# An adaptive-norm attention and expert block: the down projection in plain float32

## The chip, the cores and the metric

The kernel runs on one core of a Trainium2 chip. The metric is the device time of one launch in microseconds, as a median over runs.

## The reference, cut to what matters

One block with attention and a mixture of eight experts; 16 sequences of 256 tokens, 128 features, all in float32. The change lies in the second half:

```python
mod = (_silu(L0_c) @ L0_wmod).reshape(B, 6, 1, -1)         # sa, ca, ga, sb, cb, gb
h = _layernorm(x) * (1 + ca) + sa
x = x + ga * attention(h)                                  # gated linear attention, 128 x 128 weights
h = _layernorm(x) * (1 + cb) + sb
# experts: D = 128, H = 256, E = 8, the two best of eight by softmax(h @ Wg)
h1 = relu(einsum('ebsd,edh->ebsh', masked_h, W1) + b1)
y = einsum('ebsh,ehd->ebsd', h1, W2) + b2                  # the down projection
out = sum(y * scores, axis=0)
x = x + gb * out
```

The kernel computes all eight experts for every token, weights each hidden activation with the token's score (zero for experts not chosen), and adds the eight down projections in one accumulator.

## The kernel before, in words

The 4096 tokens are cut into 8 groups of 512. Features lie on the partitions, so one tile is 128 x 512. A round works on three groups at once: the *front* of the next group (first norm, projections to queries, keys, values and gate), the *attention* of the present one (a diagonal product, seven `level` products that double their reach, `cross`, `mix`, then norm, output product, residual, second norm, routing), and the *experts* of the one before. There are ten rounds: one of the front alone, one of front and attention, three passes of a hardware loop with two full rounds each, one without a front, and a last one of experts alone. The diagonal step (`diag`) stands at a round's start.

The order of the work is written by hand. `ORDER` (with `FIRST_ORDER` and `LAST_ORDER` for the second and the last round) is one list of steps; every engine walks the same list and issues its own part of each step, in that order, each with its own semaphore waits. An engine is a strict queue: a step that waits holds up what stands behind it on that engine.

One expert takes these steps. `up`: TensorE makes two halves of 128 hidden units in `hid_ps`. `relu`: ScalarE writes `hid`. `spread`: TensorE copies the expert's score to all partitions of `spread_ps`. `weigh`: VectorE multiplies `hid` by it into `weighted` (two buffers). `round`: ScalarE copies `weighted` into `w_hid_hi`, of type float32r. `rest`: GpSimd and VectorE subtract that from `weighted`, a half each, into `w_hid_lo`. `down`: TensorE multiplies in three float32r products (high by high, low by high, high by low; for `up` this is `split_product`) for each half, and adds all to `sum_ps`. Weights `W1` and `W2` are cut in the same way at the start, `W2` by ScalarE (`w2_hi`) and GpSimd (`w2_lo`, in the round without experts). After eight experts `final` (ScalarE) applies the gate, `back` turns the tile, `add` makes the residual sum.

On VectorE the second and third norms scale in four instructions each (`on` for the attention output, `x2n` for the second norm of the block, `xn` for the first); their transposes are TensorE's steps `norm2`, `norm3` and `norm1`. GpSimd makes the reciprocal deviations and the gated output weights `wog`. Other products (`diag`, `level`, `cross`, `mix`, `out`, `route`) multiply plain float32, at most 128 columns wide.

Of the kernel before, what the change touches and what calls it, by code (L numbers as in the profile page):

```python
# [21 lines left out]
EXPERTS = {"up", "relu", "turn", "bias", "spread", "weigh", "round", "rest", "down", "final", "back", "add"}  # L22
ORDER = [
    ("diag", 0), ("wog", 0), ("up", 0), ("level", 1), ("relu", 0), ("turn", 0), ("up", 1), ("relu", 1),
    ("spread", 0), ("weigh", 0), ("round", 0), ("level", 2), ("up", 2), ("relu", 2), ("spread", 1),
    ("weigh", 1), ("bias", 0), ("level", 3), ("round", 1), ("rest", 0), ("up", 3), ("spread", 2), ("rest", 1),
    ("level", 4), ("relu", 3), ("weigh", 2), ("up", 4), ("down", 0), ("relu", 4), ("stats1", 0),
    ("spread", 3), ("level", 5), ("weigh", 3), ("down", 1), ("round", 2), ("round", 3), ("level", 6),
    ("rest", 2), ("up", 5), ("rest", 3), ("level", 7), ("down", 2), ("spread", 4), ("relu", 5), ("cross", 0),
    ("norm1", 0), ("weigh", 4), ("mix", 0), ("spread", 5), ("weigh", 5), ("up", 6), ("relu", 6), ("down", 3),  # L30
    ("up", 7), ("round", 4), ("round", 5), ("spread", 6), ("norm2", 0), ("relu", 7), ("rest", 4), ("keys", 0),
    ("rest", 5), ("weigh", 6), ("out", 0), ("queries", 0), ("spread", 7), ("down", 4), ("weigh", 7),
    ("down", 5), ("round", 6), ("round", 7), ("vgate", 0), ("vgate", 1), ("rest", 6), ("down", 6),
    ("norm3", 0), ("rest", 7), ("decays", 0), ("down", 7), ("h2_lo", 0), ("final", 0), ("route", 0),
    ("back", 0), ("add", 0),
# [11 lines left out]
    ("weigh", 0), ("relu", 2), ("spread", 1), ("weigh", 1), ("round", 0), ("up", 3), ("spread", 2),  # L47
    ("relu", 3), ("rest", 0), ("up", 4), ("down", 0), ("weigh", 2), ("round", 1), ("spread", 3), ("relu", 4),
    ("rest", 1), ("weigh", 3), ("down", 1), ("spread", 4), ("round", 2), ("up", 5), ("rest", 2), ("weigh", 4),
    ("round", 3), ("down", 2), ("relu", 5), ("round", 4), ("spread", 5), ("rest", 3), ("up", 6), ("down", 3),  # L50
    ("weigh", 5), ("rest", 4), ("relu", 6), ("round", 5), ("spread", 6), ("up", 7), ("down", 4), ("weigh", 6),
    ("spread", 7), ("rest", 5), ("relu", 7), ("down", 5), ("weigh", 7), ("round", 6), ("round", 7),
    ("rest", 6), ("rest", 7), ("down", 6), ("down", 7), ("final", 0), ("back", 0), ("add", 0),
# [3 lines left out]
def adaln_block_kernel(nc, x, wq, wk, wv, wo, wg1, wg2, norm_w, Wg, W1, b1, W2, b2, c, wmod, out):  # L57
# [28 lines left out]
    with ExitStack() as ctx:  # L86
        def sb(name, shape, dt=F32):
            return ctx.enter_context(nc.sbuf_tensor(name, shape, dt))
# [4 lines left out]
        def sems(name, n):  # L93
# [31 lines left out]
        w2_hi, w2_lo = sb("w2_hi", [P, E, HH, D], F32R), sb("w2_lo", [P, E, HH, D], F32R)  # L125
# [31 lines left out]
        hid, weighted = sb("hid", [P, 2, HH, GROUP]), sb("weighted", [P, 2, HH, GROUP])  # L157
        w_hid_hi, w_hid_lo = (sb(n, [P, 2, HH, GROUP], F32R) for n in ("w_hid_hi", "w_hid_lo"))
# [14 lines left out]
            ["memsets", "ident", "mask0", "mask1", "mask2", "mask3", "mask4", "masks", "w1_lo", "w2_lo"])}  # L173
        ACT_SETUP = {name: n + 1 for n, name in enumerate(
            ["cond_sigmoid", "w_in_hi", "w1_hi", "b2_hi", "w2_hi"] + [f"gates{i}" for i in range(B // 4)])}
# [23 lines left out]
        up_ps, hid_ready, rest_ready = sems("up_ps", HH), sems("hid_ready", HH), sems("rest_ready", HH)  # L199
        spread_done, weighted_ready, rounded, down_done = map(sem, (  # L200
            "spread_done", "weighted_ready", "rounded", "down_done"))
# [92 lines left out]
        def _(pool):  # L294
# [33 lines left out]
            def one_round(g, par, front, attention, experts):  # L328
                ahead, now, before, older = done(g + 1), done(g), done(g - 1), done(g - 2)
                for step, i in steps(front, attention, experts):  # L330
# [21 lines left out]
                    elif step == "mix":  # L352
                        inverse_deviation(1, now)
                    elif step == "out":
                        inverse_deviation(2, now)
                    elif step == "norm3" and isinstance(g, int) and g == 0:
                        pool.wait_ge(setup_act, ACT_SETUP["w2_hi"])
                        pool.tensor_tensor(w2_lo[:], w2_sb[:], w2_hi[:].bitcast(F32),
                                           ALU.subtract).then_inc(setup_pool, 1)
                    elif step == "rest":  # L360
                        pool.wait_ge(rounded, expert_count(i, before))
                        pool.tensor_tensor(w_hid_lo[:, i % 2, 0], weighted[:, i % 2, 0], w_hid_hi[:, i % 2, 0].bitcast(F32),  # L362
                                           ALU.subtract).then_inc(rest_ready[0], 1)
# [3 lines left out]
            start_ahead(pool, [eps_added[0], eps_added[1], eps_added[2], *rstd_ready, hT_lo_ready, wog_ready],  # L367
                        [rest_ready[0]])
# [3 lines left out]
        def _(act):  # L372
# [3 lines left out]
                        [*hid_ready, rounded])  # L376
# [12 lines left out]
            def one_round(g, par, front, attention, experts):  # L389
                ahead, now, before, older = done(g + 1), done(g), done(g - 1), done(g - 2)  # L390
                for step, i in steps(front, attention, experts):
# [71 lines left out]
                    elif step == "round":  # L463
                        act.wait_ge(weighted_ready, expert_count(i, before))
# [22 lines left out]
        def _(dve):  # L487
# [463 lines left out]
```

## Time and profile before

| | |
|---|---|
| median of 3 runs | 455.11 us (454.3 to 455.4) |
| profiled execution, first to last instruction | 450.7 us |
| what lies around it, against the median | 4.4 us |
| mean granted TensorE clock in it | 0.920 |
| TensorE busy | 377.6 us (84%) |
| VectorE busy | 357.6 us (79%) |
| ScalarE busy | 229.2 us (51%) |
| GpSimd busy | 153.9 us (34%) |

PE is TensorE's matmul, PEld its weight load, DVE is VectorE, ACT ScalarE, POOL GpSimd. Times of the trace are in us from the span's start; Lnnn is a line of the kernel, where L734 is the helper that records nearly all matmuls and L765 that of the transposes, so matmuls are told apart by their tiles (`out<-in`, with buffer numbers and suffixes left out). Busy time of TensorE holds modelled ends that lie over the next start; starts are what can be trusted. A granted clock of 1.00 is 2.4 GHz, one of 0.50 is 1.2 GHz.

### The profile page before, as it was taken

The page shows a single profiled execution, that of the slowest core. Times are in us where ns is not written, and L with a number is a line of the kernel's source. Part 1 is how long each engine was busy: PE and PEld are TensorE (multiplying, and loading weights), DVE is VectorE, ACT ScalarE, POOL GpSimd, SP SyncE. Part 2 cuts the span into 40 slices and gives each one's busy share as a digit, 9 for nine tenths or more (in the row PEclk, how much of TensorE's full clock was granted, in tenths as well). Part 3 has the DMA queues.
Part 4 walks back from the last instruction along what each step waited for, and adds up shares of the span by engine and source line. Part 5 has one row for each costly group of instructions (what it writes and reads, how often), then busy time and mean ns, then how long its engine had stood idle before and what let it go on. Part 6 is the DMA issues. An engine that isn't in the chain of part 4 may idle for free.

```text
span 450.7 us, 6444 instructions
## 1 busy us (share of the span) xinstructions
PE 377.6 (84%) x1961; PEld 307.3 (68%) x1961; DVE 357.6 (79%) x832; ACT 229.2 (51%) x386; POOL 153.9 (34%) x152
## 2 busy tenths in 40 slices
PE   4647779997999885997999886998999889977894
PEld 3536669776777664776777675876787678755672
DVE  3583366989999894889999894988999899797583
ACT  1521234575556553475556453475556556444672
POOL 2450250454035321354035331353125432233252
PEclk9975666999999897999999897998999899989999
DMA  7200000000000001000100001000010000000000
GB/s 212 94 0 1 0 24 2 0 2 0 24 24 2 1 1 49 0 0 0 31 16 0 1 0 49 0 0 0 12 35 0 0 1 23 1 0 1 25 1 23
DMA packets 11451, 7.40 MB, mean 16 GB/s; under 512 B 744, under 2 KB 10784, under 8 KB 11424
## 3 DMA queue, kind: packets, MB, share of 16 engines
q1 hardware_dynamic: 11280, 6.72, 5.0%
q10 hardware_dynamic: 144, 0.39, 0.2%
q8 instruction: 8, 0.13, 0.1%
q14 instruction: 19, 0.16, 0.1%
HBM read 5.01 MB, written 2.10 MB: 16 GB/s over the span
## 4 chain that ended last, share of the span: by engine, by line
PE 39%; DVE 37%; issue 11%; POOL 7%; ACT 4%; DVEq 1%; POOLq 0%; ACTq 0%
PE sum_ps L734 8%; PE pC L734 8%; PE hid_ps L734 6%; DVE x2n L555 5%; PE pA L734 5%; POOL w_hid_lo L362 5%; DVE qk L667 4%; DVE w_hid_lo L719 3%; DVE weighted L714 3%; PE pB L734 3%; PE pD L734 2%; DVE stat L543 2%; PE spread_ps L734 2%; DVE decay L562 2%; POOL rstd L326 2%
## 5 line engine op out<-in xcount | busy, mean ns | idle before, releaser
L362 POOL TENSOR_TENSOR w_hid_lo<-weighted,w_hid_hi 128x512 fp32r<-128x512 f32 x64 | 91.0, 1430 | 148.0 <-ACT w_hid_hi L466 147.8
L461 ACT ACTIVATE hid<-hid_ps,b1T 128x512 f32<-128x512 f32 x128 | 83.1, 682 | 38.0 <-DVE weighted L714 25.4
L466 ACT ACTIVATE w_hid_hi<-weighted 128x1024 fp32r<-128x1024 f32 x64 | 67.1, 1060 | 46.3 <-DVE weighted L714 31.3
L714 DVE TENSOR_TENSOR weighted<-hid,spread_ps 128x1024 f32<-128x1024 f32 x64 | 77.6, 1212 | 11.1 <-PE spread_ps L734 7.4
L719 DVE TENSOR_TENSOR w_hid_lo<-weighted,w_hid_hi 128x512 fp32r<-128x512 f32 x64 | 61.9, 994 | 2.4 <-ACT w_hid_hi L466 2.3
L734 PE MATMUL sum_ps<-w_hid_hi,w_hi 128*128 128x512 f32 x128 | 53.8, 421 | 5.7 <-DVE w_hid_lo L719 2.9
L734 PE MATMUL hid_ps<-h_hi,w_hi 128*128 128x512 f32 x128 | 56.2, 439 | 0.9 <-ACT hid L461 0.8
L734 PE MATMUL hid_ps<-h_hi,w_lo 128*128 128x512 f32 x128 | 51.8, 405 | 0.0
L734 PE MATMUL hid_ps<-h_lo,w_hi 128*128 128x512 f32 x128 | 51.7, 404 | 0.0
L734 PE MATMUL sum_ps<-w_hid_hi,w_lo 128*128 128x512 f32 x128 | 51.1, 399 | 0.0
L734 PE MATMUL sum_ps<-w_hid_lo,w_hi 128*128 128x512 f32 x128 | 51.1, 399 | 0.0
L667 DVE TENSOR_TENSOR qk<-qk,decay 128x512 f32<-128x512 f32 x48 | 36.2, 754 | 11.2 <-PE pC L734 6.5
L324 POOL TENSOR_TENSOR var_eps<-mean_var,eps 128x4 f32<-128x4 f32 x24 | 4.8, 199 | 90.3 <-DVE mean_var L549 90.0
L734 PEld LDWEIGHTS sum_ps<-w_hid_hi,w_hi 128*128 128x128 f32 x128 | 24.6, 192 | 15.8 <-POOL w_hid_lo L362 8.1
L734 PE MATMUL spread_ps<-sT,pick 72*128 72x512 f32 x64 | 27.8, 434 | 4.2 <-DVE weighted L714 3.5
L734 PEld LDWEIGHTS hid_ps<-h_hi,w_hi 128*128 128x128 f32 x128 | 25.1, 196 | 5.8 <-ACT hid L461 2.4
L734 PEld LDWEIGHTS hid_ps<-h_hi,w_lo 128*128 128x128 f32 x128 | 24.9, 194 | 6.1
L734 PEld LDWEIGHTS sum_ps<-w_hid_hi,w_lo 128*128 128x128 f32 x128 | 24.3, 190 | 5.7
L326 POOL TENSOR_TENSOR rstd<-var_eps,minus_half 128x4 f32<-128x4 f32 x24 | 27.2, 1133 | 1.9
L734 PEld LDWEIGHTS hid_ps<-h_lo,w_hi 128*128 128x128 f32 x128 | 25.1, 196 | 3.8
L734 PEld LDWEIGHTS sum_ps<-w_hid_lo,w_hi 128*128 128x128 f32 x128 | 24.6, 192 | 4.3
L734 PE MATMUL pD<-qk 128*96 128x64 f32 (+1 forms) x128 | 17.3, 284 | 10.4 <-DVE qk L667 10.4
(179 smaller groups left out, 712.3 us busy)
## 6 DMA issues: line engine op xcount, KB each, us to landing
x_sb<-in_L_attn_x_dram SPq DMA_DIRECT2D x8, 256.0 KB, 3.0
out_dram<-res SPq DMA_DIRECT2D x8, 256.0 KB, 2.3
w_sb<-in_L_ffn_W_dram SPq DMA_DIRECT2D x1, 1024.0 KB, 6.8
wmod_sb<-in_L_wmod_dram ACTq DMA_DIRECT2D x1, 384.0 KB, 3.3
wg_sb<-in_L_attn_wg_dram SPq DMA_DIRECT2D x2, 64.0 KB, 3.4
w_in<-in_L_attn_wq_dram SPq DMA_DIRECT2D x1, 64.0 KB, 2.6
w_in<-in_L_attn_wk_dram SPq DMA_DIRECT2D x1, 64.0 KB, 2.2
w_in<-in_L_attn_wv_dram SPq DMA_DIRECT2D x1, 64.0 KB, 2.3
```

What stands on the lines that cost most here:

```text
L324: pool.tensor_tensor(var_eps[:, i], mean_var[:, i, :, 1], eps4[:], ALU.add).then_inc(eps_added[i], 1)
L326: pool.tensor_tensor(rstd[:, i], var_eps[:, i], minus_half[:], ALU.pow).then_inc(rstd_ready[i], 1)
L362: pool.tensor_tensor(w_hid_lo[:, i % 2, 0], weighted[:, i % 2, 0], w_hid_hi[:, i % 2, 0].bitcast(F32), ALU.subtract).then_inc(rest_ready[0 ...
L461: act.activation(hid[:, i % 2, j], hid_ps[j][:], ACT.Relu, bias=b1T[:, i * HH + j:i * HH + j + 1]).then_inc(hid_ready[j], 1)
L466: act.activation(w_hid_hi[:, i % 2], weighted[:, i % 2], ACT.Copy).then_inc(rounded, 1)
L543: last = dve.bn_stats(stat[:, i, t], src[:, t])
L555: last = dve.tensor_scalar(out_tile[:, t], src[:, t], mean_var[:, i, t, 0:1], rstd[:, i, t:t + 1], ALU.subtract, ALU.mult)
L562: return dve.tensor_tensor(decay[m + 1][:], pair[:, :, 0], pair[:, :, 1], ALU.mult)
L667: dve.tensor_tensor(part_view, part_view, over.unsqueeze(3).to_broadcast([D, 2, blocks, m]), ALU.mult).then_inc(carried[i + 1], 1)
L714: dve.tensor_tensor(weighted[:, i % 2], hid[:, i % 2], spread_ps[:].unsqueeze(1).to_broadcast([P, HH, GROUP]), ALU.mult).then_inc(weighted ...
L719: dve.tensor_tensor(w_hid_lo[:, i % 2, 1], weighted[:, i % 2, 1], w_hid_hi[:, i % 2, 1].bitcast(F32), ALU.subtract).then_inc(rest_ready[1], 1)
L734: return pe.matmul(o, lhsT, rhs, start=start, stop=stop)
```

## The change

The steps `round` and `rest` go, with `w_hid_hi`, `w_hid_lo`, `w2_hi` and `w2_lo`. `down` waits for `weighted` itself and multiplies it with the loaded `W2` in plain float32, one product for each half. `weighted` has three buffers, and `weigh` waits for the `down` of three experts before. `ORDER` and `LAST_ORDER` are written anew; `FIRST_ORDER` stays.

```diff
 ORDER = [
     ("diag", 0), ("wog", 0), ("up", 0), ("level", 1), ("relu", 0), ("turn", 0), ("up", 1), ("relu", 1),
-    ("spread", 0), ("weigh", 0), ("round", 0), ("level", 2), ("up", 2), ("relu", 2), ("spread", 1),
-    ("weigh", 1), ("bias", 0), ("level", 3), ("round", 1), ("rest", 0), ("up", 3), ("spread", 2), ("rest", 1),
-    ("level", 4), ("relu", 3), ("weigh", 2), ("up", 4), ("down", 0), ("relu", 4), ("stats1", 0),
-    ("spread", 3), ("level", 5), ("weigh", 3), ("down", 1), ("round", 2), ("round", 3), ("level", 6),
-    ("rest", 2), ("up", 5), ("rest", 3), ("level", 7), ("down", 2), ("spread", 4), ("relu", 5), ("cross", 0),
-    ("norm1", 0), ("weigh", 4), ("mix", 0), ("spread", 5), ("weigh", 5), ("up", 6), ("relu", 6), ("down", 3),
-    ("up", 7), ("round", 4), ("round", 5), ("spread", 6), ("norm2", 0), ("relu", 7), ("rest", 4), ("keys", 0),
-    ("rest", 5), ("weigh", 6), ("out", 0), ("queries", 0), ("spread", 7), ("down", 4), ("weigh", 7),
-    ("down", 5), ("round", 6), ("round", 7), ("vgate", 0), ("vgate", 1), ("rest", 6), ("down", 6),
-    ("norm3", 0), ("rest", 7), ("decays", 0), ("down", 7), ("h2_lo", 0), ("final", 0), ("route", 0),
-    ("back", 0), ("add", 0),
+    ("spread", 0), ("weigh", 0), ("level", 2), ("up", 2), ("relu", 2), ("spread", 1), ("weigh", 1),
+    ("bias", 0), ("level", 3), ("up", 3), ("down", 0), ("spread", 2), ("level", 4), ("relu", 3), ("weigh", 2),
+    ("up", 4), ("down", 1), ("relu", 4), ("stats1", 0), ("spread", 3), ("level", 5), ("weigh", 3),
+    ("level", 6), ("up", 5), ("down", 2), ("level", 7), ("spread", 4), ("relu", 5), ("cross", 0), ("norm1", 0),
+    ("weigh", 4), ("mix", 0), ("spread", 5), ("weigh", 5), ("up", 6), ("down", 3), ("relu", 6), ("up", 7),
+    ("down", 4), ("spread", 6), ("norm2", 0), ("relu", 7), ("keys", 0), ("weigh", 6), ("down", 5), ("out", 0),
+    ("queries", 0), ("spread", 7), ("weigh", 7), ("down", 6), ("vgate", 0), ("vgate", 1), ("norm3", 0),
+    ("decays", 0), ("h2_lo", 0), ("down", 7), ("final", 0), ("route", 0), ("back", 0), ("add", 0),
 ]
 ...
 LAST_ORDER = [
     ("up", 0), ("relu", 0), ("up", 1), ("turn", 0), ("spread", 0), ("bias", 0), ("relu", 1), ("up", 2),
+    ("weigh", 0), ("relu", 2), ("spread", 1), ("weigh", 1), ("up", 3), ("down", 0), ("spread", 2), ("relu", 3),
+    ("up", 4), ("down", 1), ("weigh", 2), ("spread", 3), ("relu", 4), ("weigh", 3), ("spread", 4), ("up", 5),
+    ("down", 2), ("weigh", 4), ("relu", 5), ("spread", 5), ("up", 6), ("down", 3), ("weigh", 5), ("relu", 6),
+    ("spread", 6), ("up", 7), ("down", 4), ("weigh", 6), ("down", 5), ("spread", 7), ("relu", 7), ("weigh", 7),
+    ("down", 6), ("down", 7), ("final", 0), ("back", 0), ("add", 0),
 ]
 ...
-        hid, weighted = sb("hid", [P, 2, HH, GROUP]), sb("weighted", [P, 2, HH, GROUP])
-        w_hid_hi, w_hid_lo = (sb(n, [P, 2, HH, GROUP], F32R) for n in ("w_hid_hi", "w_hid_lo"))
+        DEEP = 3
+        hid, weighted = sb("hid", [P, 2, HH, GROUP]), sb("weighted", [P, DEEP, HH, GROUP])
 ...
                     elif step == "weigh":
                         dve.wait_ge(hid_ready[HH - 1], expert_count(i, before))
                         dve.wait_ge(spread_done, expert_count(i, before))
-                        for half in rest_ready:
-                            wait_expert(dve, half, i - 2, before)
-                        dve.tensor_tensor(weighted[:, i % 2], hid[:, i % 2],
+                        wait_expert(dve, down_done, i - DEEP, before)
+                        dve.tensor_tensor(weighted[:, i % DEEP], hid[:, i % 2],
 ...
                     elif step == "down":
                         if i == 0 and (isinstance(g, int) and g == 1 or not isinstance(g, int)):
-                            pe.wait_ge(setup_pool, POOL_SETUP["w2_lo"])
-                        for half in rest_ready:
-                            pe.wait_ge(half, expert_count(i, before))
+                            pe.wait_ge(w2_loaded, 16)
+                        pe.wait_ge(weighted_ready, expert_count(i, before))
                         for j in range(HH):
-                            mm(sum_ps[:], w2_hi[:, i, j], w_hid_hi[:, i % 2, j], start=False, stop=False)
-                            mm(sum_ps[:], w2_hi[:, i, j], w_hid_lo[:, i % 2, j], start=False, stop=False)
-                            last = mm(sum_ps[:], w2_lo[:, i, j], w_hid_hi[:, i % 2, j], start=False,
+                            last = mm(sum_ps[:], w2_sb[:, i, j], weighted[:, i % DEEP, j], start=False,
                                       stop=i == E - 1 and j == HH - 1)
                         last.then_inc(down_done, 1)
```

## Rows read from the trace of the kernel before

**Rows 1.** Busy time by round: length, busy us (count) of PE, PEld, DVE, ACT, POOL; clock.
```profile
69.05:118.14 49.09, 44.77 (x240) 36.73 (x241) 44.00 (x105) 27.40 (x47) 17.19 (x16) 0.94 0.00 1
...
219.41:267.14 47.73, 43.59 (x242) 35.51 (x240) 43.83 (x103) 27.58 (x47) 17.41 (x16) 0.96 0.04 11
...
369.28:414.75 45.47, 39.92 (x219) 32.44 (x218) 37.70 (x84) 23.13 (x37) 13.87 (x12) 0.96 0.02 6
414.75:450.70 35.95, 28.20 (x116) 19.64 (x114) 21.58 (x34) 19.41 (x29) 11.81 (x8) 1.00 0.05 15
```

**Rows 2.** TensorE's waits in six rounds, 84 to 380 us: total, times, longest.
```profile
PE pD L765 <- DVE on L555: 11.4, 6, 1.9
...
PE pB L765 <- DVE x2n L555: 3.9, 6, 0.7
PE spread_ps L734 <- DVE weighted L714: 3.1, 6, 0.6
...
PE sum_ps L734 <- DVE w_hid_lo L719: 1.3, 3, 0.4
```

**Rows 3.** TensorE in order of time, one steady round: start, us, instruction, idle before.
```profile
246.28 0.39 PE L734 MATMUL sum_ps<-w_hid_hi,w_hi 128*128 128x512 f32 x1
...
247.68 0.40 PE L734 MATMUL hid_ps<-h_hi,w_hi 128*128 128x512 f32 x1
...
249.07 0.40 PE L734 MATMUL spread_ps<-sT,pick 72*128 72x512 f32 x1
251.37 0.66 PE L765 MATMUL pD<-ident,on 128*128 128x128 f32 x4 [1.90 <-DVE on L555]
```

**Rows 4.** Groups of VectorE: busy us, mean ns of one, idle before.
```profile
L714 DVE TENSOR_TENSOR weighted<-hid,spread_ps 128x1024 f32<-128x1024 f32 x64 | 77.6, 1212 | 11.1 <-PE spread_ps L734 7.4
L719 DVE TENSOR_TENSOR w_hid_lo<-weighted,w_hid_hi 128x512 fp32r<-128x512 f32 x64 | 61.9, 994 | 2.4 <-ACT w_hid_hi L466 2.3
```

**Rows 5.** VectorE and GpSimd in order of time, around the three norms.
```profile
195.44 1.10 DVE L555 TENSOR_SCALAR xn<-x_sb,mean_var,rstd 128x128 f32<-128x128 f32 x4
...
202.05 3.05 DVE L555 TENSOR_SCALAR on<-og,mean_var,rstd 128x128 f32<-128x128 f32 x4 [0.29 <-POOL rstd L326]
...
212.98 2.51 DVE L555 TENSOR_SCALAR x2n<-x,mean_var,rstd 128x128 f32<-128x128 f32 x4
...
201.98 2.51 POOL L362 TENSOR_TENSOR w_hid_lo<-weighted,w_hid_hi 128x512 fp32r<-128x512 f32 x2
```

**Rows 6.** Four tiles' matmuls: duration ns min/median/max, first and last start, form.
```profile
L734 PE MATMUL pC<-wr_sb,h2T x64: 170/256/362, 67.4 to 413.9; 128*128 128x8 f32 x64
...
L734 PE MATMUL pB<-qraw,qk x64: 269/275/561, 20.6 to 370.1; 128*128 128x128 f32 x64
...
L734 PE MATMUL pD<-w_in_lo,hT_hi x16: 277/280/415, 18.5 to 361.8; 128*128 128x256 f32 x16
...
L734 PE MATMUL sum_ps<-w_hid_lo,w_hi x128: 388/396/628, 84.9 to 445.0; 128*128 128x512 f32 x128
```

**Rows 7.** TensorE's level 5 and the scaling that follows on VectorE.
```profile
188.41 1.00 PE L734 MATMUL pC<-qk 128*128 128x64 f32 x8
...
189.45 0.69 DVE L667 TENSOR_TENSOR qk<-qk,decay 128x512 f32<-128x512 f32 x1 [0.24 <-PE pC L734]
```

**Rows 8.** The round without experts: VectorE and GpSimd at `on` and `x2n`.
```profile
50.38 1.51 DVE L555 TENSOR_SCALAR on<-og,mean_var,rstd 128x128 f32<-128x128 f32 x4 [1.40 <-POOL rstd L326]
...
59.21 4.55 POOL L358 TENSOR_TENSOR w_lo<-w_sb,w_hi 128x2048 fp32r<-128x2048 f32 x1
...
61.96 3.07 DVE L555 TENSOR_SCALAR x2n<-x,mean_var,rstd 128x128 f32<-128x128 f32 x4
```

**Rows 9.** Busy time in three stretches behind the transposes of `on`.
```profile
150.10:153.50 3.40, 3.39 (x13) 3.07 (x14) 2.29 (x3) 2.23 (x5) 0.00 (x0) 0.50 0.00 0
...
205.10:209.00 3.90, 3.85 (x22) 3.14 (x23) 3.51 (x7) 3.15 (x6) 0.00 (x0) 1.00 0.00 0
...
402.70:406.10 3.40, 3.40 (x11) 2.72 (x10) 2.91 (x12) 0.23 (x1) 0.75 (x2) 0.50 0.00 0
```

More of the change, by code:

```diff
@@ L46 @@
     ("up", 0), ("relu", 0), ("up", 1), ("turn", 0), ("spread", 0), ("bias", 0), ("relu", 1), ("up", 2),
[L47 to L53, printed above, removed]
+    ("weigh", 0), ("relu", 2), ("spread", 1), ("weigh", 1), ("up", 3), ("down", 0), ("spread", 2), ("relu", 3),
[3 more added lines that the diff above has]
+    ("down", 6), ("down", 7), ("final", 0), ("back", 0), ("add", 0),
 ]
@@ L172, in adaln_block_kernel @@
         POOL_SETUP = {name: n + 1 for n, name in enumerate(
-            ["memsets", "ident", "mask0", "mask1", "mask2", "mask3", "mask4", "masks", "w1_lo", "w2_lo"])}
+            ["memsets", "ident", "mask0", "mask1", "mask2", "mask3", "mask4", "masks", "w1_lo"])}
         ACT_SETUP = {name: n + 1 for n, name in enumerate(
-            ["cond_sigmoid", "w_in_hi", "w1_hi", "b2_hi", "w2_hi"] + [f"gates{i}" for i in range(B // 4)])}
+            ["cond_sigmoid", "w_in_hi", "w1_hi", "b2_hi"] + [f"gates{i}" for i in range(B // 4)])}
         DVE_SETUP = {name: n + 1 for n, name in enumerate(
@@ L197, in adaln_block_kernel @@
         route_step = dict(enumerate(sems("route_step", 12), 1))
[L199 to L201 removed]
+        up_ps, hid_ready = sems("up_ps", HH), sems("hid_ready", HH)
+        spread_done, weighted_ready, down_done = map(sem, ("spread_done", "weighted_ready", "down_done"))
         def done(group):
@@ L355, in one_round @@
                         inverse_deviation(2, now)
[L356 to L363, printed above, removed]
                 if isinstance(g, int) and g == 0:
                     pool.wait_ge(setup_act, ACT_SETUP[f"gates{B // 4 - 1}"])
-            start_ahead(pool, [eps_added[0], eps_added[1], eps_added[2], *rstd_ready, hT_lo_ready, wog_ready],
-                        [rest_ready[0]])
+            start_ahead(pool, [eps_added[0], eps_added[1], eps_added[2], *rstd_ready, hT_lo_ready, wog_ready])
             rounds(pool, one_round)
@@ L375, in _ @@
                               onT_ready, h2T_ready, h2_hi_ready, s12_ready, sT_ready, sum_taken],
-                        [*hid_ready, rounded])
+                        [*hid_ready])
             act.wait_ge(c_loaded, 16)
@@ L462, in one_round @@
                                            bias=b1T[:, i * HH + j:i * HH + j + 1]).then_inc(hid_ready[j], 1)
-                    elif step == "round":
-                        act.wait_ge(weighted_ready, expert_count(i, before))
-                        wait_expert(act, down_done, i - 2, before)
-                        act.activation(w_hid_hi[:, i % 2], weighted[:, i % 2], ACT.Copy).then_inc(rounded, 1)
                     elif step == "final":
@@ L711, in one_round @@
                         dve.wait_ge(spread_done, expert_count(i, before))
-                        for half in rest_ready:
-                            wait_expert(dve, half, i - 2, before)
-                        dve.tensor_tensor(weighted[:, i % 2], hid[:, i % 2],
+                        wait_expert(dve, down_done, i - DEEP, before)
+                        dve.tensor_tensor(weighted[:, i % DEEP], hid[:, i % 2],
                                           spread_ps[:].unsqueeze(1).to_broadcast([P, HH, GROUP]),
                                           ALU.mult).then_inc(weighted_ready, 1)
-                    elif step == "rest":
-                        dve.wait_ge(rounded, expert_count(i, before))
-                        dve.tensor_tensor(w_hid_lo[:, i % 2, 1], weighted[:, i % 2, 1], w_hid_hi[:, i % 2, 1].bitcast(F32),
-                                          ALU.subtract).then_inc(rest_ready[1], 1)
                     elif step == "add":
```

7 lines of the change are left out of this document (2 added, 5 removed).

## The prediction, made before the changed kernel ran

> **What bounds the kernel now.** I read busy time from one diagonal step to the next (one round) first, then TensorE's waits, then one round's instructions in order of time. The stretches by round show a steady round of 47.7 us in which TensorE is busy for 43.6 and VectorE for 43.8 us, ScalarE for 27.6 and GpSimd for 17.4 [rows 1]. So two engines are nearly full, and what ScalarE loses (the rounding) pays only where one of the two waits for it. Which of the full engines needs less once its waits are gone? TensorE's waits tell: the largest is for `on`, 11.4 us in six rounds; then `x2n` (3.9 us), `spread` (3.1 us) and the remainder copies (1.3 us) [rows 2]. The order of time shows the first one bare: `spread` starts at 249.07 and takes 0.23 us, the transposes of `on` start at 251.37, so TensorE is silent for 2.07 us, a little more than the 1.90 us given as idle, because the modelled ends run over the next start [rows 3]. Apart from such silences TensorE issues one matmul right behind the other. I therefore cost the change on TensorE: what its matmuls gain or lose, and which silences go or come. VectorE loses work and has room afterwards.
>
> **Removed from VectorE, ScalarE and GpSimd.** VectorE loses 64 half remainders of 0.99 us, 61.9 us busy [rows 4], 7.7 us a round; GpSimd loses the other halves and ScalarE the roundings. What that is worth is read from TensorE's waits. `on` waits for VectorE, whose four scaled copies took 3.05 us from 202.05 against 1.10 us for the same four on `xn`, and in the slow case GpSimd was writing two remainders from 201.98 (2.51 us) [rows 5]. Without them `on` ends at 203.15 and not at 205.10, and the new order also puts a second `down` ahead of its transposes, so I cost this silence at nothing afterwards: 2.07 us gained a round. Nothing is late next there. The cover would be gone if the two `down` were not ready, but their weighted tiles are made two and more steps before.
>
> The waits for remainders (1.3/6, with 0.17 us for the overrun: 0.4 us) go, and so does the one for `spread` (3.1/6 and 0.17: 0.7 us), since VectorE no longer has remainders ahead of the weighting [rows 2]. Removed in all: 3.15 us a round.
>
> **The plain product.** `down` issues six rounded matmuls of 512 columns, 246.28 to 247.68, so 1.40 us, 0.232 us each [rows 3]. After the change it issues two plain float32 products of 512 columns. No plain product that wide exists in the trace; the narrow ones show that each is two instructions (`pB<-qraw,qk`: 64 for 8 groups of 4) [rows 6]. The floor is 0.232 us an instruction, as rounded: 0.93 us a `down`. For the slope I take the shortest durations of each width, where nothing is queued before: plain, 170 ns at 8 columns and 269 ns at 128, so 0.825 ns a column; rounded, 277 ns at 256 and 388 ns at 512, so 0.434 ns a column [rows 6]. A plain instruction thus costs 1.9 times as much a column. Carried to 512 columns it is 269 + 384 x 0.825 = 586 ns long; a rounded one is 388 ns long and comes every 232 ns, so 156 ns of each are overlapped, and the plain one comes every 0.43 us. A `down` becomes 4 x 0.43 = 1.72 us, 0.32 us more; 2.6 us more a round. The upper end is twice the rounded pace, 0.464 us an instruction, 1.86 us a `down`, 3.7 us more a round; I take the slope, since it comes from the plain rows themselves. The 128-column loads of weights lie behind matmuls of 0.43 us.
>
> The Trainium skill speaks against the change here: its page "FP8 and Floating Point Precision", section "TensorE Precision Notes", counts four passes through the array for a true float32 product, where the three rounded products make three. Four thirds of 1.40 us would be 1.87 us, which is the upper end above; the rows on duration put it a little below, and no run so far shows one of 512 columns.
>
> **The new order.** Two places lose their filling. Between `level` 5 and 6 there was a `down`; now TensorE has nothing there. Level 6 needs the scaled `qk`, which VectorE starts after level 5: the level starts at 188.41 and takes some 0.8 us, the scaling stands at 189.45 for 0.69 us [rows 7], so TensorE is silent for about 1.0 us. At `x2n` the old order has three `down` between `out` and the transposes, the new one only one: 3 x 1.40 - 1.72 = 2.5 us less cover. The path there loses half a remainder (0.99 us) and 1.4 us of `x2n` itself (2.51 us beside GpSimd's remainders, 1.10 without) [rows 4, 5], 2.4 us. So the wait stays, but GpSimd, without remainders, now goes straight to `wog`, which will lie under the start of `x2n`; the `on` of the round without experts ran into `wog` and took 1.51 us for 1.10 [rows 8]. I take +0.4 us, with 0 and +0.7 as bounds (no overlap, and the whole `wog`). The third buffer lets the weighting run ahead; its wait is for a `down` that stands at least two TensorE steps before, and I cost it at nothing. If it were late, the relu, the next `spread` and the next `up` would be queued behind it.
>
> A round at full clock then changes by 2.6 + 1.0 + 0.4 - 3.15 = +0.8 us: a small loss. Six such rounds: +4.8 us.
>
> **The clock.** After the transposes of `on` the granted clock is 0.50 for 3.4 us in five rounds of seven (first at 150.1, last at 402.7), while at 205.1 it stays at 1.00 [rows 9]. TensorE is busy throughout such a stretch (3.39 of 3.40 us), so half of it is lost, 1.7 us. What the engine did before each was to stand silent for the 2.07 us above. With that silence gone, and the new ones 1.0 and 1.1 us long, I expect full clock there in the four steady rounds concerned: 4 x 1.7 = 6.8 us gained, with nothing as the other bound.
>
> **The ends.** In the round without experts GpSimd's remainder of `W2` (4.55 us) runs until 63.76, under `x2n`, which takes 3.07 us instead of 1.1 [rows 5, 8]; it goes: 2.0 us gained, with no other wait in its place. ScalarE's rounding of `W2` I cost at nothing: TensorE waits for VectorE and GpSimd in that round. The next round is 1.4 us longer than a steady one, at a mean clock of 0.94 [rows 1]; a shorter silence before it may give back between 0 and 1.4, I take 1.0. The round without a front (45.5 us [rows 1]) has the dearer `down` and the hole at level 6, gains the `on` wait and perhaps its slow stretch, and keeps only a `spread` and a `down` to cover `x2n`: between -0.8 and +0.9, I take 0. The last round (36.0 us, TensorE busy 28.2 [rows 1]) pays 2.6 for `down` and about 1.4 where `spread` 4 now stands right behind `spread` 3 and must wait for a weighting between (1.21 us [rows 4] and its hand-over); I put its waits for roundings and remainders, which go, at 3.2 of the silent 7.7: +0.8. Transfers do not change.
>
> **Sum.** +4.8 - 6.8 - 2.0 - 1.0 + 0 + 0.8 = -4.2 us. The profiled execution's span of 450.7 us becomes 446.5; the runs' median is 455.1, 4.4 us above that span, so 450.9, said as 451.
>
> **Rivals.**
> 1. *The plain product at twice the rounded pace* (1.86 us). For it: nothing wide was measured. Against: the slope of the plain rows. Place: every `down`, TensorE being dense around nearly all. 0.14 x 64 = 9 us: 460, slower. The gain is eaten from 1.79 us a `down` on.
> 2. *The clock falls all the same*, at the holes at level 6 or `x2n`. For it: in five of seven rounds a silence of 2.07 us was enough. Against: silences under 1 us were followed by no such stretch in those rounds. At the old rate the 6.8 us are not gained: 458; above 455 from three such stretches on.
> 3. *The holes moved*: `x2n` waits the whole 0.7 in six rounds (+1.8), and the round without a front loses its 0.9: 454, no change. For it: the wait for `x2n` is there now. Against: `wog` would have to begin exactly with `x2n`.
> 4. *The plain product is no dearer a column than a rounded one*: 0.93 us a `down`. Against 1.72 that is 64 x 0.79 = 51 us less of TensorE; the level steps and `x2n`, with less cover, would wait more, and I let them take a half: about 425. Against it stands the ratio of 1.9 above.
>
> **Numbers.** Forecast 0.57 (0.49 of it faster by over 0.3%, which is about what a measurement of this kernel can tell from no change, 0.08 within); rival 1: 0.13, slower; rival 2: 0.16, of which 0.12 slower and 0.04 within; rival 3: 0.08, within; rival 4: 0.06, faster. Faster 0.55, same 0.20, slower 0.25. The forecast's own range is 447 to 455 (the bounds at `x2n`, after the first round and in the round without a front, -3.6 and +3.7 together); the one that holds eight in ten reaches into rivals 1 and 2, 442 to 461, and leaves out rival 4 and the far ends of 1 and 2.
>
> **What would show it.** In the profile after: `sum_ps` matmuls 256 in number, coming every 0.43 us; no idle time of TensorE before the transposes of `on`; about 1 us before level 6 (`pD<-qk`) and 1.1 us before those of `x2n`; VectorE busy below 300 us with `x2n` near 1.1 to 1.5 us for four; granted clock 1.00 after `on`; a steady round of 46.0 to 47.0 us; `x2n` of the first round 2 us shorter. A pace above 0.447 us, or slow stretches in most rounds, would make it wrong.

## The result and the profile after

The changed kernel takes 425.7 us (425.3 to 426.9), the kernel before beside it 454.7: a ratio of 0.938 [0.935, 0.941], where the prediction had 451. The profiled execution spans 424.0 us for 450.7.

Busy time by round of the kernel after, with the columns of [rows 1] (start:end, length, busy us and count of PE, PEld, DVE, ACT, POOL, clock, DMA):

```profile
20.60:66.04 45.44, 33.16 (x160) 29.38 (x159) 25.14 (x69) 12.88 (x26) 11.55 (x10) 0.62 0.02 6
66.04:112.63 46.59, 43.62 (x225) 31.69 (x225) 32.76 (x98) 20.11 (x40) 5.62 (x8) 1.00 0.01 1
159.01:204.91 45.90, 43.35 (x223) 31.63 (x223) 31.97 (x91) 20.07 (x39) 5.62 (x8) 1.00 0.04 11
204.91:251.08 46.17, 43.52 (x226) 31.75 (x225) 32.50 (x96) 20.13 (x39) 5.62 (x8) 1.00 0.04 11
251.08:296.98 45.90, 43.35 (x224) 31.64 (x224) 31.98 (x92) 20.07 (x39) 5.62 (x8) 1.00 0.04 11
342.79:388.90 46.11, 41.68 (x209) 29.43 (x207) 28.44 (x82) 15.63 (x32) 2.42 (x4) 1.00 0.02 7
388.90:424.00 35.10, 27.89 (x92) 16.12 (x91) 12.27 (x18) 11.47 (x19) 0.00 (x0) 0.99 0.05 15
```

The steady round at 204.91 is 1.6 us shorter than the one of [rows 1], at full clock. Two rounds of the kernel before that stand in none of the rows of the prediction are the first after each jump back of the hardware loop:

```profile
166.20:219.41 53.21, 44.34 (x240) 35.96 (x240) 43.25 (x99) 27.65 (x47) 17.21 (x16) 0.94 0.03 10
267.14:321.73 54.59, 46.50 (x240) 37.94 (x240) 43.56 (x101) 27.91 (x47) 17.09 (x16) 0.91 0.03 10
```

They became 45.90 us each (159.01 and 251.08): 7.3 + 8.7 = 16.0 us of the profile's 26.7 lie in these two. The rest: up to the end of the first round with attention -3.0 (that round is 3.8 us shorter and starts 0.8 later), the next round -2.5, three steady ones -1.6 to -1.7 each, the last two together -0.2.

TensorE's waits of the kernel after in the same six rounds as [rows 2], here 66 to 342 us (total, times, longest):

```profile
PE pB L738 <- DVE x2n L533: 6.1, 6, 1.1
PE pD L707 <- DVE qk L645: 4.7, 6, 0.8
PE pA L738 <- DVE xn L533: 1.9, 6, 0.3
PE spread_ps L892 <- ACT sumT L453: 1.2, 5, 0.2
```

The waits for `on`, for the weighting and for the remainders are gone; those for `x2n` and before level 6 (`pD<-qk`) stand where the new order leaves TensorE without a `down`. Before, `pD<-qk` had two waits, 8.9 us in all, and this second-largest row of TensorE's waits fell into the gap of [rows 2]:

```profile
PE pD L734 <- DVE qk L667: 8.9, 2, 4.5
```

Two waits of 4.5 us, one in each of the two long rounds. Behind each of them the granted clock is 0.50 for 6.83 us, which costs up to 3.4 us more:

```profile
174.01:180.84 6.83, 4.78 (x15) 4.19 (x16) 4.75 (x8) 1.84 (x3) 1.28 (x1) 0.50 0.00 1
276.41:283.24 6.83, 6.34 (x22) 5.57 (x22) 4.82 (x8) 2.43 (x3) 1.28 (x1) 0.50 0.00 0
```

What VectorE did before the first of them is in the chain of waits of the kernel before (start, us, what; `issue` is waiting for nothing that the profile shows, DVEq VectorE's sequencer, L235 the line of the hardware loop):

```profile
168.49 0.06 DVEq L235
168.55 2.77 issue
171.32 0.06 DVEq L235
171.38 3.01 issue
...
174.49 0.70 DVE at L654
```

VectorE jumps back at 168.49, waits 2.77 us, does one step of 0.06, waits 3.01 and only then goes on. At the second jump the two waits are 2.73 and 2.70 us. In the kernel after, the last instruction of a pass starts at 161.21 and the first of the next at 161.93 (VectorE in order of time):

```profile
161.21 0.68 DVE L697 TENSOR_TENSOR res<-spread_ps,x 128x512 f32<-128x512 f32 x1
161.93 0.69 DVE L632 TENSOR_TENSOR at<-pB,ident 128x512 f32<-128x512 f32 x1
```

The plain product came out as costed. TensorE in order of time, a `down` and what follows:

```profile
242.57 1.88 PE L707 MATMUL sum_ps<-weighted,w_sb 128*128 128x512 f32 x4
243.89 0.68 PE L707 MATMUL pD<-w_in_hi,hT_hi 128*128 128x256 f32 x1
244.41 0.28 PE L707 MATMUL pD<-w_in_lo,hT_hi 128*128 128x256 f32 x1
244.53 0.28 PE L707 MATMUL pD<-w_in_hi,hT_lo 128*128 128x256 f32 x1
```

From 242.57 to 244.41 it is 1.84 us, of which 0.12 belong to the first 256-column product (244.41 to 244.53 is its own pace): 1.72 us a `down`, 0.43 an instruction.

### The profile page after: what moved, and what is told of

Its sections match the earlier page's. It is cut to its first block, busy times and chain, and to the rows that moved or that the text cites. A ratio compares the mean times of both kernels' runs of the same rounds, so it can differ in the third digit from the quotient of the medians.

```text
span 424.0 us, 5772 instructions
## 1 busy us (share of the span) xinstructions
PE 374.1 (88%) x1833; PEld 273.6 (65%) x1833; DVE 268.3 (63%) x768; ACT 166.6 (39%) x321; POOL 56.2 (13%) x87
## 4 chain that ended last, share of the span: by engine, by line
PE 76%; DVE 17%; ACT 3%; issue 3%; DVEq 0%; POOL 0%; POOLq 0%; ACTq 0%
PE sum_ps L707 24%; PE hid_ps L707 21%; PE pC L707 8%; PE pA L707 5%; PE pB L707 4%; PE spread_ps L707 4%; PE pD L707 3%; DVE x2n L533 2%; DVE weighted L691 2%; DVE qk L645 2%; DVE xn L533 2%; DVE stat L521 2%; PE pA L738 1%; PE pB L738 1%; DVE decay L540 1%
## 5 line engine op out<-in xcount | busy, mean ns | idle before, releaser
L707 PE MATMUL sum_ps<-weighted,w_sb 128*128 128x512 f32 x256 | 119.9, 592 | 0.0
L691 DVE TENSOR_TENSOR weighted<-hid,spread_ps 128x1024 f32<-128x1024 f32 x64 | 78.0, 1218 | 31.9 <-PE spread_ps L707 16.6
L707 PEld LDWEIGHTS sum_ps<-weighted,w_sb 128*128 128x128 f32 x256 | 47.7, 189 | 36.3 <-issue 31.5
L707 PE MATMUL hid_ps<-h_hi,w_hi 128*128 128x512 f32 x128 | 57.2, 447 | 0.7 <-ACT hid L445 0.5
L707 PE MATMUL hid_ps<-h_hi,w_lo 128*128 128x512 f32 x128 | 50.4, 394 | 0.0
L707 PE MATMUL hid_ps<-h_lo,w_hi 128*128 128x512 f32 x128 | 50.2, 392 | 0.0
L707 PE MATMUL spread_ps<-sT,pick 72*128 72x512 f32 x64 | 37.4, 585 | 2.0 <-DVE weighted L691 1.4
L707 PEld LDWEIGHTS hid_ps<-h_hi,w_hi 128*128 128x128 f32 x128 | 24.2, 189 | 7.0 <-issue 2.4
L707 PEld LDWEIGHTS hid_ps<-h_hi,w_lo 128*128 128x128 f32 x128 | 24.0, 188 | 5.6
L707 PEld LDWEIGHTS hid_ps<-h_lo,w_hi 128*128 128x128 f32 x128 | 24.3, 190 | 5.0 <-issue 1.7
L707 PE MATMUL pD<-qk 128*96 128x64 f32 (+1 forms) x128 | 16.1, 270 | 7.1 <-DVE qk L645 7.1
L707 PEld LDWEIGHTS pA<-qk 128*64 128x64 f32 (+1 forms) x128 | 13.8, 178 | 11.9 <-DVE qk L645 6.0
L707 PEld LDWEIGHTS pD<-qk 128*96 128x96 f32 (+1 forms) x128 | 14.7, 184 | 9.4 <-DVE qk L645 9.1
L707 PEld LDWEIGHTS pC<-qk 128*128 128x128 f32 x128 | 17.5, 200 | 4.0 <-issue 1.7
L707 PE MATMUL pA<-qk 128*64 128x64 f32 (+1 forms) x128 | 14.8, 264 | 5.6 <-DVE qk L645 5.6
L342 POOL TENSOR_TENSOR hT_lo<-hT,hT_hi 128x512 fp32r<-128x512 f32 x8 | 10.3, 1281 | 71.3 <-ACT hT_hi L388 71.3
L674 DVE TENSOR_TENSOR x<-pA,x_sb 128x512 f32<-128x512 f32 x8 | 5.5, 692 | 21.2 <-PE pA L707 21.2
L707 PEld LDWEIGHTS spread_ps<-sT,pick 72*128 72x128 f32 x64 | 12.1, 189 | 10.6 <-issue 4.5
```

The lines of the kernel that those rows point to most:

```text
L342: pool.tensor_tensor(hT_lo[:], hT[:], hT_hi[:].bitcast(F32), ALU.subtract).then_inc(hT_lo_ready, 1)
L674: dve.tensor_tensor(x2[:, par], pA[:].rearrange("p (c d) -> p c d", c=NT), x_sb[:, par], ALU.add).then_inc(x2_ready, 1)
L691: dve.tensor_tensor(weighted[:, i % DEEP], hid[:, i % 2], spread_ps[:].unsqueeze(1).to_broadcast([P, HH, GROUP]), ALU.mult).then_inc(weigh ...
L707: return pe.matmul(o, lhsT, rhs, start=start, stop=stop)
```

## The experiments

All ratios are against the kernel before, run on the same chip.

**Where the wait at the jump back comes from.** The page's rows of transfers give a hint: the queue that loads instructions moved 19 packets before and 7 after.

```profile
q14 instruction: 19, 0.16, 0.1%
```
```profile
q14 instruction: 7, 0.06, 0.0%
```

By either row a packet is some 8 KB. The trace counts 190 instructions of VectorE ahead of the loop's first pass and 285 in each pass, after the change 189 and 255. That gave a theory F: instructions come in blocks, and the loop runs from the store if it touches few enough of them. The Trainium skill, page "Runtime: NRT & Kernel Launch", section "Instruction fetch mechanics", says that the instruction store of most engines is refilled by a queue of the engine's own in blocks of 256 instructions, two of which it holds, and that a taken branch to an address outside them waits for a fetch. The waits of 2.77 and 3.01 us agree with the last point; on the block's size the runs below say something else. Three runs move or lengthen the loop by instructions that do nothing.

```diff
 before_plus4, before_plus112 (VectorE, in the set-up, ahead of the loop):
+            for _ in range(8):        # 224 in before_plus112; two waits make one instruction
+                dve.wait_ge(setup_act, ACT_SETUP["cond_sigmoid"])
             dve.wait_ge(setup_act, ACT_SETUP["cond_sigmoid"])
 after_body13 (VectorE, at the start of one_round):
+                for _ in range(0 if isinstance(g, int) else 12):
+                    dve.wait_ge(setup_act, ACT_SETUP["cond_sigmoid"])
                 for step, i in steps(front, attention, experts):
```

> The kernel before with eight satisfied waits on a semaphore, which the compiler packs into four instructions, on VectorE far ahead of the hardware loop; nothing else is changed. Theory F (VectorE's instruction store holds four blocks of 128 instructions and reads one block ahead; the loop of 285 instructions begins one instruction ahead of a block's border, touches four blocks, and with the one read ahead pushes its own first block out, so that each jump back waits for the fetch): four instructions more put the loop's start behind the border, the loop touches three blocks, and the two waits of about 3 us at each jump back go, with the 3.4 us of half clock behind them: (53.2 + 54.6 - 2 x 47.7) = 12 to 16 us less, 439 to 443 us. Rival L (the stall belongs to the loop's length or to the jump itself): 454 to 456 us, the stall unchanged. Rival W (it is a wait for other engines' work at the turn): 454 to 456 us.

Measured: 438.65 us, ratio 0.965 [0.962, 0.968], 15 us less for four instructions more, just under the range expected. The two rounds behind the jumps are steady ones now (47.47 and 47.59 us):

```profile
167.87:215.34 47.47, 43.34 (x240) 35.47 (x239) 43.34 (x99) 27.55 (x47) 17.43 (x16) 0.96 0.04 11
263.21:310.80 47.59, 43.49 (x240) 35.61 (x240) 43.48 (x100) 27.55 (x47) 17.43 (x16) 0.96 0.04 11
```

> The changed kernel with 13 instructions of satisfied waits more in the loop's body on VectorE (268 for 255, the waits in two places, at the rounds' starts). Theory F: the body of 255 ends three instructions ahead of a block's border; with 13 more it touches a fourth block, and the stall at the two jumps back returns: 12 to 16 us, 438 to 442 us. Rival (the stall went with the removed work, the rounding and the remainders, or with the shorter rounds): 13 short waits in each of three passes, under 2 us in all, 425.5 to 427.5 us.

Measured: 443.07 us, 0.976 [0.973, 0.979], 17 us over the changed kernel and 1 us over the range expected; in its chain of waits the two waits are back, and its rounds behind the jumps take 53.30 and 53.08 us:

```profile
161.49 2.79 issue
164.38 2.97 issue
...
168.03 0.70 DVE at L634
```

> The kernel before with 112 instructions of satisfied waits at the same place on VectorE, in its set-up. Theory F: the loop now begins 111 instructions behind a block's border, 111 + 285 = 396 is more than 3 x 128, so it touches four blocks again and the stall at the jumps back is there as in the kernel before: 455 us and whatever the 112 waits cost at the start (0 to 6 us), 455 to 461. Rival: any longer way to the loop takes the stall away, 439 to 449 us.

Measured: 455.46 us, 1.003 [1.001, 1.006]. The total is what F said, but it is split otherwise: VectorE starts its first operation 11.4 us later (its wait at `c_act` is 16.9 us for 5.5 before), and at each jump back one wait stands where the kernel before has two:

```profile
DVE c_act L497 <- issue: 16.9, 1, 16.9
DVE at L656 <- issue: 4.9, 2, 2.5
```

So a wait is there again after 112 instructions more, as F has it, but one and not two. By F 17 instructions lie ahead of the next border here, and the second fetch goes on behind them. Which block size fits all five? Count from the border that lies one instruction behind the loop's start in the kernel before (the two waits with one step between). With blocks of 128: before, the loop touches 1 + 128 + 128 + 28, four blocks, and waits; after, 2 + 128 + 125, three, and doesn't; plus 4 touches three and doesn't; plus 112 touches four and waits; body plus 13 touches four and waits. With blocks of 256 from that border the loops of plus 4 and plus 112 would touch two blocks alike, and only one of them waits; from the next border on, the kernel before would touch two as plus 4 does. Of the five only plus 112 decides against 256, and blocks of 64 or 32 instructions would pass the same count, with six against five and ten against nine. What speaks for 128 among these is how many packets one pass fetches (the kernel before, 168 to 268 us):

```profile
q14 instruction: 5, 0.04, 0.1%
```

The same row, five packets of 8 KB, stands in a pass of body plus 13 (161 to 261) and of plus 112 (179 to 277); in plus 4 (163 to 263) and in the changed kernel (161 to 253) a pass has no such row. Five are four blocks and one ahead; six or ten blocks would want more packets, if a packet is a block. So it is shown that VectorE's instructions are fetched again in each pass with the wait and in none without it; that the store holds four blocks and reads one ahead is F's reading, not seen by itself.

**The product alone, and the order.**

```diff
 before_plain (the kernel before):
-   weighted [P, 2, HH, GROUP], w_hid_hi, w_hid_lo, w2_hi, w2_lo in down
+   weighted [P, 4, HH, GROUP]; round and rest still run, nobody reads them, but down still waits for them
+                            last = mm(sum_ps[:], w2_sb[:, i, j], weighted[:, i % 4, j], start=False,
 after_oldorder (the changed kernel):
-ORDER, LAST_ORDER as written anew
+ORDER, LAST_ORDER of the kernel before without their ("round", i) and ("rest", i)
```

> The kernel before with the plain down projection alone: the order of steps, the rounding and the remainders stay (the last two as work that nobody reads), weighted has four buffers, and down multiplies the loaded weights with weighted in plain float32. Theory P (the price stands as the prediction had it: 0.32 us more a down, 2.6 us a round, 64 downs, where TensorE is dense, less 0.4 us a round for the wait on the remainders): 20 - 3 = 17 us more, 468 to 474 us, the stall at the jumps back still there. Rival A (before, VectorE was as much the bound as TensorE, and the dearer product falls into TensorE's silences): 453 to 460 us.

Measured: 453.01 us, 0.997 [0.993, 1.000]. Theory P falls: 64 `down` that are 0.32 us dearer cost nothing that the runs can tell. TensorE's waits in six rounds show where about half of it went (in [rows 2]: `on` 11.4, `x2n` 3.9, `spread` 3.1, remainders 1.3):

```profile
PE pD L766 <- DVE on L555: 9.7, 6, 1.6
PE pD L735 <- DVE qk L667: 9.2, 2, 4.6
PE spread_ps L735 <- DVE weighted L715: 1.7, 5, 0.3
PE pB L766 <- DVE x2n L555: 1.6, 6, 0.3
```

The longer product fills some 7 us of waits for VectorE. The clock gives back some 5 us more: behind the shorter silence at `on` (1.6 us idle for 1.9) three of the five stretches of half clock are gone, 1.7 us each, and the steady round at 217.99 takes 47.09 us at a clock of 1.00, for 47.73 at 0.96. Together that is 12 of the 15 us that 48 dearer `down` would add in these rounds; the rest was not taken apart. The wait at the jump back (9.2) is untouched: it doesn't hang on the product.

> The changed kernel with the two orders of steps of the kernel before, the rounding and the remainders struck out of them: the new operations without the new order. VectorE's loop keeps its 255 instructions, so no stall at the jumps back. Theory O (what was gained beside the stall comes from the removed operations; the new order gives back about 1 us a round at level 6 and 1.2 us at x2n by leaving them without a down): level 6 and x2n lose their holes, on gets one of up to 1.3 us: 416 to 422 us. Rival N (the new order carries the gain, because a down is ready there when TensorE comes to it): 429 to 438 us. Between (the order is worth nothing): 423 to 428.

Measured: 407.6 us, 0.896 [0.893, 0.900], below every case of the three. The new operations in the old order are 18 us faster than the changed kernel. TensorE's waits in six rounds are down to these two rows, and a steady round is 43.74 us:

```profile
PE spread_ps L897 <- ACT sumT L458: 1.2, 5, 0.2
PE pB L712 <- issue: 0.5, 2, 0.3
```

**Which holes the new order makes.**

```diff
 after_fill6:     ("level", 5), ("weigh", 3), +("down", 2), ("level", 6), ("up", 5), -("down", 2), ("level", 7)
 after_fillx2n:   ("up", 7), -("down", 4), ... ("weigh", 6), -("down", 5), ("out", 0), ("queries", 0),
                  ("spread", 7), +("down", 4), ("weigh", 7), +("down", 5), ("down", 6)
 after_oldlast:   LAST_ORDER alone as before, without round and rest
```

> The changed kernel with one step moved: down 2 stands between level 5 and level 6 in place of behind up 5. Theory H (the hole of 0.95 us before level 6 is bare, and a down of 1.72 us with its weighted tile ready fills it; level 7 keeps an up of 2.8 us ahead of it): 7 rounds by 0.8 to 0.95 us, 418 to 420.5 us. Rival (the weighted tile isn't ready, or the wait comes up again before level 7 or cross): 424 to 428 us.

Measured: 420.66 us, 0.928 [0.924, 0.932], just above what Theory H wanted. The row `PE pD L707 <- DVE qk`, 4.7 us, is gone from its waits, and no other has grown.

> The changed kernel with two steps moved: down 4 and down 5 stand behind spread 7, between out and the transposes of x2n, as in the kernel before, in place of behind up 7 and before out. Theory H (the hole of 1.2 us before the transposes of x2n, 2.8 us in the round without a front, is bare; on has room for a down less ahead of it): 6 x 1.1 + 2.5 = 9 us less, less 0 to 2 us for the wait for on and for onT: 415 to 419 us. Rival (the downs are missed where they stood, and the wait moves to on or onT): 424 to 429 us.

Measured: 419.37 us, 0.924 [0.921, 0.927], again just above its Theory H; here the row for `x2n`, 6.1 us, is gone, and `on` stays without one.

> The changed kernel with the last round alone in the order of before (rounding and remainders struck out). Theory S (spread 4 right behind spread 3 must wait for a weighting between, 1.94 us in the last round, and the old last order has no such place): 1.5 to 2.5 us less, 423 to 424.5 us. Rival (the wait comes up at another step of the last round, which is bound by VectorE's weightings): 425 to 427 us.

Measured: 426.05 us, 0.940 [0.936, 0.945], no difference that the runs can tell. In the profile the last two rounds take 79.9 us for 81.2, somewhat less than Theory S wanted, and the first round with experts 47.3 for 46.6 at a mean clock of 0.97 for 1.00, which takes half of it back. So it can't be said whether the step pays.

The two fills give 5 and 6 of the 18 us; each takes its own row and leaves the other's as it was, but the two were not run together. The remaining 7 were not taken apart; the smaller waits for `xn` (1.9) and before `cross` (0.9), which the old order also lacks, are candidates.

**What GpSimd's remainders did to the norms.**

```diff
 after_gp, oldorder_gp (GpSimd, behind the reciprocal deviations):
+                    elif step in ("norm2", "norm3"):
+                        ...
+                        for h in range(2):
+                            last = pool.tensor_tensor(dead[:, n, h], w1_sb[:, 4 * h:4 * h + 2], w1_sb[:, 4 * h + 2:4 * h + 4], ALU.subtract)
```

> The changed kernel with two dead subtractions of 128x512 on GpSimd, as the remainders were, set right at the scaling of on and at that of x2n in every round with attention; nothing reads them. Theory G (GpSimd's writes lengthened VectorE's scaling, and that made the waits for on and x2n): on goes from 1.1 to about 3 us and x2n from 1.1 to about 2.5 us, the hole before the transposes of x2n grows by 1.4 us in seven rounds, that of on by up to 1.5: 436 to 446 us. Rival (the scaling was long for another reason, such as VectorE's own remainders): on and x2n stay at 1.1 us, 425 to 427 us.

Measured: 451.5 us, 0.995 [0.991, 0.998]: 26 us more, nearly all that the change gained, and 5 us above the range expected. VectorE's scalings, first of this run, then of the changed kernel (busy us, mean ns of one):

```profile
L541 DVE TENSOR_SCALAR on<-og,mean_var,rstd 128x128 f32<-128x128 f32 x32 | 24.8, 832 | 3.5 <-POOL rstd L321 3.5
L541 DVE TENSOR_SCALAR x2n<-x,mean_var,rstd 128x128 f32<-128x128 f32 x32 | 23.7, 800 | 0.3 <-POOL rstd L321 0.3
```
```profile
L533 DVE TENSOR_SCALAR x2n<-x,mean_var,rstd 128x128 f32<-128x128 f32 x32 | 10.0, 374 | 0.3 <-POOL rstd L319 0.3
L533 DVE TENSOR_SCALAR on<-og,mean_var,rstd 128x128 f32<-128x128 f32 x32 | 9.3, 354 | 3.5 <-POOL rstd L319 3.5
```

Two subtractions at each of the two norms put 0.45 us, in the mean, on each of the eight scalings of a round. TensorE's wait for `x2n` in six rounds is 17.6 us for 6.1, 11.5 more, and stretches of half clock come back behind it (mean clock of the run 0.935 for 0.959, the round at 165.1 us 0.95 for 1.00). The expected range had `x2n` at 1.4 us a round in place of 1.9 and left out the clock.

> The changed kernel with the order of the kernel before and with the two dead subtractions of 128x512 on GpSimd at the scaling of on and at that of x2n in every round with attention. Theory G (GpSimd's writes at these two places make the waits of the kernel before, and the clock falls behind the silence at on): on scales in about 3 us, the silence of about 2 us before its transposes is back in seven rounds, with half clock behind it in some: 2.1 + 0.5 + up to 1.7 us a round, 423 to 438 us. Rival (the order covers the longer scaling by downs): 407 to 412 us.

Measured: 421.99 us, 0.930 [0.927, 0.932], 14 us over the old order without the dead work: just under the range expected. `on` waits again (9.6 us in six rounds, 1.6 the longest), `x2n` is covered by the three `down` ahead of it, and the steady rounds keep full clock behind a silence of 1.8 us at `on`.

**What the plain product costs when TensorE is the bound.**

```diff
 after_r3, oldorder_r3: weighted in F32R, w2_hi = rounded W2
-                            last = mm(sum_ps[:], w2_sb[:, i, j], weighted[:, i % DEEP, j], ...
+                            for n in range(3):
+                                last = mm(sum_ps[:], w2_hi[:, i, j], weighted[:, i % DEEP, j], ...
```

> The changed kernel with three float32r products for each half in down in place of one plain float32 product: VectorE writes weighted in float32r at no step more, and the weights are rounded once in the round without experts. Left out is the remainder: all three products are the high part by the high part, so only the time of the TensorE work is that of the kernel before. Theory P (TensorE is dense now and the price of 0.32 us a down lies on the path): 64 x 0.32 = 20 us less, of which the holes at level 6, x2n and cross take up to a third: 405 to 413 us. Rival A (as in the kernel before with the plain product alone, the price falls into silences): 421 to 426 us.

Measured: 412.7 us, 0.909 [0.906, 0.912], 13 us under the changed kernel: two thirds of 20 us, inside Theory P's range, at its upper end; `x2n` waits 8.1 us in six rounds for 6.1.

> The changed kernel with the order of the kernel before (rounding and remainders struck out) and with three float32r products for each half in down, all three the high part by the high part: the remainder is left out, only TensorE's time is that of the kernel before. Theory P (in this order TensorE has hardly a silence left, so the 0.32 us a down that the plain product costs more lies wholly on the path): 64 x 0.32 = 20 us under the run with the old order, 386 to 391 us. Rival A (VectorE or ScalarE is next, and the cheaper product turns into waits for them, as 7 of 20 us did with the new order): 394 to 402 us.

Measured: 391.05 us, 0.861 [0.858, 0.864], 16.6 us under the old order with the plain product. The same price of a `down` is worth nothing, 13 and 16.6 us as TensorE's waits vanish. Theory P holds, at the end of its range.

## Why the prediction was wrong, step by step

The failed step is "A round at full clock then changes by ... Six such rounds": it took all six full rounds for steady ones and changed nothing at the loop's jump back. Two of the six began with VectorE waiting 5.8 us (first jump) and 5.4 us (second) for its own instructions, and a loop shorter by 30 instructions no longer has that wait, whatever those instructions did. By before_plus4 it was worth 15 of some 28 us: TensorE's two waits of 4.5 us and the half clock behind them. The rows for it were there: an `issue` of 2.77 and 3.01 us in the chain, the second row of TensorE's waits, and two stretches of half clock of 6.83 us that the prediction's count of 3.4 us stretches leaves out.

The other terms:

- *Silence at `on`*: costed as gone, gone; the reason given (GpSimd's remainders lengthen the scaling) is what after_gp and oldorder_gp show by putting the same work back.
- *Plain product*: 1.72 us forecast and measured. But "TensorE being dense" did not hold before the change (before_plain: 0 for 20 us); it holds without the remainders, most of all in the old order (16.6 of 20; 13 in the new one).
- *Waits removed*, 3.15 us a round: too small. Without the remainders, in the old order, the waits for `x2n` and `xn` vanish too, and a steady round falls from 47.87 (before_plus4) to 43.74 us, 4.1 less, where the prediction's terms without the new order make 2.6 - 3.15 - 1.7 = -2.25. oldorder_r3, in which a `down` takes TensorE as long as before, has 41.33: so rounding and remainders were worth 6.5 us for 3.15 + 1.7 forecast, and the plain product cost 2.4 for 2.6. A steady round of before_plus4, after_oldorder and oldorder_r3:

```profile
215.34:263.21 47.87, 43.69 (x242) 35.61 (x240) 43.85 (x103) 27.62 (x47) 17.43 (x16) 0.96 0.04 11
199.54:243.28 43.74, 43.12 (x226) 31.56 (x224) 32.63 (x96) 20.13 (x39) 5.61 (x8) 1.00 0.04 12
193.26:234.59 41.33, 40.80 (x241) 34.09 (x240) 32.42 (x95) 20.03 (x39) 5.64 (x8) 1.00 0.04 13
```

- *New order*: level 6 (1.0 forecast, 0.8 idle and 0.17 of overrun measured) and the wait at `x2n` (1.1; 1.0 and 0.17) are right by themselves; but set against the old order, in which neither waits, they and the rest cost 2.4 us a steady round, not 1.4, and 18 us a run.
- *Clock*: full after `on` in every round, as forecast. *First round*: -2.0 forecast, -3.0 measured up to its end. *The round behind it*: +0.8 and -1.0 forecast, -2.5 measured. *Last two*: -0.2 for +0.8.
- *What lies around the span*: taken as 4.4 us. The run whose profile is shown after spans 424.0 of 425.7 us, so it is 1.7 there; the 4.4 set the span of one execution against the median of others (a run of the kernel before that spans 450.7 took 452.4). That is 2.7 us of the forecast too many.

By these terms the steady round was forecast at 46 to 47 us and is 46.2: that it fell into the range is luck in part, as the two errors in it, the waits (-1.9) and the order (+1.0), partly cancelled. Rival 4 named about 425 us for a pace that isn't there: a time that fits is no evidence for its mechanism.

In medians: the wait at the jump back -15; the new operations in the old order -31 (438.65 to 407.6); the new order +18. Together -28, for 29 measured. How the -31 splits depends on what comes first: the plain product about 0 beside the remainders (before_plain) and then rounding and remainders -31, or rounding and remainders -48 (438.65 to 391.05) and then the plain product +17. GpSimd's two subtractions at each norm account for 14 when put back; the rest was not taken apart. These are differences between runs on different chips, on which the kernel before took 453.6 to 454.7 us, so each is good to about 1 us.

## What to carry to other kernels

Before a steady round is multiplied, list the length of every round and explain the odd ones: a hardware loop's jump back cost VectorE up to 5.8 us here, and four idle instructions ahead of the loop were worth 15 us. A longer operation on a busy engine can be free while that engine waits for another (before_plain), and costs nearly its full price once the waits are gone (oldorder_r3); so test a new order against the old one with the same operations, as each was written for the waits of its own time. In this kernel, elementwise work on GpSimd is to be kept away from VectorE's instructions that others wait for, even where GpSimd itself has time to spare.

## What the runs showed of the hardware

- VectorE's loop of 285 instructions waited 2.77 + 3.01 us at the first jump back and 2.73 + 2.70 at the second; moved by 4 instructions it didn't, moved by 112 it waited once at each, 2.8 us. One of 255 didn't wait; with 13 more it waited 2.79 + 2.97.
- Satisfied waits are not free in number: 224 of them, 112 instructions, delayed VectorE's first operation by 11.4 us, 0.1 us each.
- Two 128x512 subtractions on GpSimd (2.50 us) and `wog` behind them (0.72 us) stretched four 128x128 scalings on VectorE to 3.24 us; in the changed kernel, beside `wog` alone, they take 1.31. The Trainium skill, page "SBUF — State Buffer", section "SBUF: two separate sides", has a port pair that the two engines share as an exclusive lock for some of VectorE's instructions, held for the whole instruction, with the loser fully blocked. The trace agrees: one scaling gets through beside each GpSimd instruction and takes as long as that one, as the single rows at 206.80 and 206.85 show; undisturbed it takes 0.34 us. That a lock does this is the page's account, not seen by itself.

```profile
205.56 2.50 POOL L353 TENSOR_TENSOR dead<-w_sb 128x512 f32<-128x512 f32 x2
208.02 0.72 POOL L334 TENSOR_TENSOR wog<-won,gates 128x256 f32<-128x256 f32 x1
205.85 3.24 DVE L541 TENSOR_SCALAR x2n<-x,mean_var,rstd 128x128 f32<-128x128 f32 x4
...
206.80 1.26 POOL L353 TENSOR_TENSOR dead<-w_sb 128x512 f32<-128x512 f32 x1
206.85 1.30 DVE L541 TENSOR_SCALAR x2n<-x,mean_var,rstd 128x128 f32<-128x128 f32 x1
```
- A plain float32 matmul of 128x512 comes as two instructions of 0.43 us each, one in float32r as one of 0.23 [rows 3].
